# Turning rows two pairs ahead in the typed-score passes of a graph network

## Chip, cores and metric

The kernel runs on one core of a Trainium2 chip. The metric is the device time of one execution in microseconds (us); lower is better. TensorE (PE) multiplies and transposes, ScalarE (ACT) masks and copies, VectorE (DVE) does arithmetic and scans, GpSimd (POOL) gathers rows, SyncE (SP) issues the plain loads and stores. Each engine runs its own instructions in order, and semaphores tie the engines together.

## The reference, cut to what matters

Four graph layers follow each other on 50000 nodes of 128 features and 25000 edges, each as `x = x + layer(relu(layernorm(x)))`. Two of them score each edge by its type and are the place of the change:

```python
# layer 1, "hgt": 8 heads of 16, two edge types r
k_r = einsum('nhd,hde->nhe', k, a_rel[r])          # k, q, v are linear in h
score = sum(q[dst] * k_r[src], -1) * p_rel[r] * scale
e = where(edge_type == r, exp(score - segment_max(score, dst)), 0)
out += segment_sum(v_r[src] * e / segment_sum(e, dst)[dst], dst)

# layer 3, "cat": 4 heads of 32, four edge types
xj, xi = xt[et, src], xt[et, dst]                  # xt[t] = x @ W[t]
scores = leaky_relu(einsum('ehd,khd->ehk', concat(xi, xj), att_vectors), 0.2)
alpha = einsum('ehk,k->eh', scores, softmax(confounder_probs))
a = exp(alpha - segment_max(alpha, seg)[seg])      # seg = (type, dst)
out = segment_sum(xj * a / segment_sum(a, seg)[seg] * importance[et], dst) + ...
```

## The kernel before

The stages of the program are separate blocks that run one after another. The function `typed_scores` is one such block and is called twice: for hgt (tiles named `hgt_edge_*`) and for cat (`cat_edge_*`). The edges, sorted by destination, are cut into 196 tiles of 128. Two tiles make a *pair* (98 pairs, NP), and 7 pairs of hgt or 14 of cat make a *group*.

What happens to a pair i:

- GpSimd gathers its 256 source rows into `G` (one gather for each tile, four places of four tiles). SyncE loads the positions of the ends (`ep`) and the rows of the destinations' blocks (`q`).
- ScalarE, `masked(i)`: four activations at L1993 write the rows, each times a 0/1 column that picks the edge's type, to `hm` (three places).
- TensorE, `turn(i)`: four transposes at L2156 put `hm` into one bank `psT` (two banks in hgt, one in cat).
- ScalarE, `evict(i)`: one activation at L2001 copies the bank to `hT` (three places).
- TensorE: psQ at L2168 picks the destination rows with the one-hot tile `oh`, made by VectorE's `one_hot(i)`; psO at L2175 multiplies `hT` by the weights. psQ waits until `take(i-2)` is done, psO until `hT` of i is there.
- ScalarE, `output(i)`: copies of psO (and of psQ in hgt). VectorE, `take(i)`: products and sums that give the scores.

Once a group VectorE also works on all of the group's scores: `finish`, `up`, `down`, `add_up`, `fill_back` and `divide`, each at a fixed number of pairs behind (2, 3, 4, 6, 7, 8 in hgt; 2, 3, 5, 8, 10, 12 in cat), and in each iteration they stand ahead of `take`. `up` needs the transposed scores (psS, L2184, at L2089) and the group's mask tiles `mk`. SyncE loads the masks of a later group at L1956 right behind the stores of a finished group's statistics at L1963.

The order of all this is written out by hand. TensorE's loop, for i from 1, does psQ and psO of pair i-1 and then `turn(i)`. ScalarE's loop does `evict(i-1)`, `output(i-2)`, `masked(i+1)`:

```python
for i in range(NP + EXP + 1):
    if 0 <= i - 1 < NP:
        evict(i - 1)
    if 0 <= i - 2 < NP:
        output(i - 2)
    if i + 1 < NP:
        masked(i + 1)
```

Of the kernel before, what the change touches and what calls it, by code (L numbers as in the profile page):

```python
# [1884 lines left out]
def typed_scores(nc, K, hgt, V, EE):  # L1885
# [3 lines left out]
    NP = C // 2  # L1889
# [12 lines left out]
    with ExitStack() as ctx:  # L1902
# [27 lines left out]
        def out_of(i, t):  # L1930
            return psO[i % 2][:, t * WO:(t + 1) * WO] if hgt else psO[2 * (i % 2) + t][:, 0:WO]

        with nc.Block(no_gpsimd_drain=True) as block:
            @block.gpsimd
            def _(eng):
                for g in range(C // GS):
                    for t in range(GS):
                        c = g * GS + t
                        if t % 2 == 0 and c >= RG * GS:
                            eng.wait_ge(s.hm, (c - RG * GS) // 2 + 1)  # L1940
                        gather(eng, table, K.src_row[:, c:c + 1], G[:, g % RG, t, :], g_in[g % RG])
# [40 lines left out]
            @block.scalar  # L1982
            def _(eng):
                eng.preload_act_table(ACT.Exp)

                def masked(i):
                    g, k = divmod(i, 2)
                    eng.wait_ge(g_in[g % RG], 16 * GS * (g // RG + 1))
                    if i >= RM:
                        eng.wait_ge(s.turned, i - RM + 1)  # L1990
                    for t in range(2):
                        for j in range(2):
                            ins = eng.activation(hm[:, i % RM, t, j, :], G[:, g % RG, 2 * k + t, :], ACT.Relu,  # L1993
                                                 scale=pick[:, j, 2 * i + t:2 * i + t + 1])
                    ins.then_inc(s.hm, 1)

                def evict(i):
                    eng.wait_ge(s.turned, i + 1)
                    if i >= RT:
                        eng.wait_ge(s.made, i - RT + 1)  # L2000
                    eng.activation(hT[:, i % RT, :, :, :].rearrange("p t j q -> p (t j q)"), psT[i % NT][:, :], ACT.Copy).then_inc(s.hT, 1)  # L2001

                def output(i):
                    eng.wait_ge(s.made, i + 1)
                    if hgt:
                        if i >= 2:
                            eng.wait_ge(s.taken, i - 1)
                        eng.activation(qs[:, i % 2, :, :], psQ[i % 2][:, 0:2 * QW].rearrange("p (t w) -> p t w", t=2), ACT.Copy)
                        eng.activation(V[:, 2 * i:2 * i + 2, :], psO[i % 2][:, :].rearrange("p (t w) -> p t w", t=2)[:, :, D:2 * D], ACT.Copy
                                       ).then_inc(s.out, 1)  # L2010
                    else:
                        if i >= 3:
                            eng.wait_ge(s.taken, i - 2)
                        for t in range(2):
                            ins = eng.activation(ev[:, i % 3, t, :], out_of(i, t)[:, 0:W1], ACT.Copy,
                                                 scale=K.parity[:, 0, 2 * i + t:2 * i + t + 1])
                        ins.then_inc(s.out, 1)

                masked(0)
                for i in range(NP + EXP + 1):  # L2020
                    if 0 <= i - 1 < NP:
                        evict(i - 1)
                    if 0 <= i - 2 < NP:
                        output(i - 2)
                    if i + 1 < NP:
                        masked(i + 1)
                    g, k = divmod(i - EXP, PG)
                    if k == 0 and 1 <= g <= NG:
                        eng.wait_ge(s.to_exp, g)
                        eng.activation(er[:, :, :], er[:, :, :], ACT.Exp).then_inc(s.exped, 1)  # L2030
# [117 lines left out]
            @block.tensor  # L2148
            def _(eng):
                def turn(i):  # L2150
                    eng.wait_ge(s.hm, i + 1)
                    if i >= NT:
                        eng.wait_ge(s.hT, i - NT + 1)
                    for t in range(2):
                        for j in range(2):
                            mm = eng.transpose(psT[i % NT][:, (2 * t + j) * P:(2 * t + j + 1) * P], hm[:, i % RM, t, j, :], K.ident[:, :])  # L2156
                    mm.then_inc(s.turned, 1)

                turn(0)
                for i in range(1, NP + TURN + 1):  # L2160
                    j = i - 1
                    if j < NP:
                        eng.wait_ge(q_in[j % RQ], 16 * (j // RQ + 1))
                        eng.wait_ge(s.oh, j + 1)
                        if j >= 2:
                            eng.wait_ge(s.taken, j - 1)
                        for t in range(2):
                            mm = eng.matmul(psQ[j % 2][:, t * QW:(t + 1) * QW], oh[:, j % RO, t, :], q[:, j % RQ, t, :], start=True, stop=True)  # L2168
                        mm.then_inc(s.qx, 1)
                        eng.wait_ge(s.hT, j + 1)  # L2170
                        if j >= 2:
                            eng.wait_ge(s.out, j - 1)
                        for t in range(2):
                            for m in range(2):
                                mm = eng.matmul(out_of(j, t), hT[:, j % RT, t, m, :], weights[:, m, :], start=(m == 0), stop=(m == 1))  # L2175
                        mm.then_inc(s.made, 1)
                    if i < NP:
                        turn(i)
                    g, k = divmod(i - TURN, PG)
                    if k == 0 and 1 <= g <= NG:  # L2180
                        eng.wait_ge(s.sq, g)
                        if g >= 2:
                            eng.wait_ge(s.to_exp, g - 1)
                        eng.transpose(psS[0:ln, 0:P], sq[:, (g - 1) % 2, :], K.ident[:, :]).then_inc(s.scores_turned, 1)  # L2184
# [1018 lines left out]
```

## Time and profile before

| | us |
|---|---|
| median of 3 runs | 5739.47 |
| lowest, highest | 5731.22, 5757.27 |
| the profiled execution | 5724.63 |
| its span, first to last instruction | 5722.9 |
| busy: PE, DVE, ACT, POOL | 4600.6, 4263.1, 3435.5, 3222.6 |
| masks of hgt, first to last start (L1993) | 3945.1 to 4263.6 |
| masks of cat, first to last start (L1993) | 5005.8 to 5355.7 |

The page's busy shares are means over stages with different limits; what a change inside one pass is worth is read from that pass. In the rows below, PEld is TensorE's weight load, of which there is one for each matmul or transpose instruction: its starts show when TensorE issues, and the idle time in square brackets shows what it stood still for. "issue" in a bracket means that the profile shows no wait; it can stand where a semaphore wait was not recorded.

### The profile page before, as it was taken

The page shows a single profiled execution, that of the slowest core. Times are in us where ns is not written, and L with a number is a line of the kernel's source. Part 1 is how long each engine was busy: PE and PEld are TensorE (multiplying, and loading weights), DVE is VectorE, ACT ScalarE, POOL GpSimd, SP SyncE. Part 2 cuts the span into 40 slices and gives each one's busy share as a digit, 9 for nine tenths or more (in the row PEclk, how much of TensorE's full clock was granted, in tenths as well). Part 3 has the DMA queues.
Part 4 walks back from the last instruction along what each step waited for, and adds up shares of the span by engine and source line. Part 5 has one row for each costly group of instructions (what it writes and reads, how often), then busy time and mean ns, then how long its engine had stood idle before and what let it go on. Part 6 is the DMA issues. An engine that isn't in the chain of part 4 may idle for free. (4 is left out here: it accounts for less than half of the span.)

```text
span 5722.9 us, 103069 instructions
## 1 busy us (share of the span) xinstructions
PE 4600.6 (80%) x28203; PEld 3939.8 (69%) x28203; DVE 4263.1 (74%) x16158; ACT 3435.5 (60%) x9440; POOL 3222.6 (56%) x3003
## 2 busy tenths in 40 slices
PE   4999999999986979969969879776976757688565
PEld 3777777777765968959959778544766746466465
DVE  4678888779985877968868778784767857567654
ACT  1677777777755867858848668544763436566300
POOL 0777777766666636636456366124633366455276
PEclk6999999999997989979989989756997879899755
DMA  2999876655544645636546445586654557645222
GB/s 72 173 196 204 204 205 209 196 195 192 188 155 110 146 97 129 144 78 147 125 97 147 104 118 148 150 250 172 150 112 134 169 150 212 167 107 114 56 83 77
DMA packets 1111724, 841.45 MB, mean 147 GB/s; under 512 B 210586, under 2 KB 1063678, under 8 KB 1110832
## 3 DMA queue, kind: packets, MB, share of 16 engines
q1 hardware_dynamic: 1030852, 706.29, 46.2%
q0 software_dynamic: 77040, 128.08, 10.3%
q8 instruction: 236, 3.87, 0.3%
q14 instruction: 332, 2.72, 0.2%
q10 hardware_dynamic: 3264, 0.50, 0.1%
HBM read 390.83 MB, written 448.11 MB: 147 GB/s over the span
## 5 line engine op out<-in xcount | busy, mean ns | idle before, releaser
L777 POOL DMA_INDIRECT gat_G<-table,k_src_row x980 | 1052.5, 1074 | 515.4 <-PE gat_psE L1595 280.2
L1355 DVE SCALAR_TENSOR_TENSOR gat_Gw<-gat_own,gat_al,gat_Gw 128x128 f32<-128x128 f32 x1960 | 553.2, 338 | 126.2 <-ACT gat_Gw L1488 104.2
L1594 PE MATMUL gat_psG<-gat_ends_at,gat_Gw 128*128 128x128 f32 x3920 | 616.9, 281 | 31.4 <-issue 19.4
L1488 ACT ACTIVATE gat_Gw<-gat_G,gat_al 128x128 f32<-128x128 f32 x1960 | 611.8, 404 | 25.1 <-issue 16.6
L1594 PEld LDWEIGHTS gat_psG<-gat_ends_at,gat_Gw 128*128 128x128 f32 x3920 | 528.9, 196 | 43.3 <-issue 24.9
L1606 PE MATMUL gat_psZ<-gat_aggT,t_gat_wh 128*128 128x256 f32 x1960 | 522.5, 390 | 14.6 <-ACT gat_hT L1503 12.8
L467 POOL TENSOR_TENSOR nodes_rstd<-nodes_var,k_half 128x14 f32<-128x14 f32 x138 | 361.0, 2616 | 287.2 <-DVE nodes_var L533 276.9
L1496 ACT ACTIVATE gat_aggT<-gat_psG 128x512 f32<-128x512 f32 x490 | 292.5, 597 | 221.9 <-PE gat_psE L1595 114.1
L1595 PE MATMUL gat_psE<-gat_ends_at,gat_wex 128*128 128x128 f32 x1960 | 384.9, 279 | 0.0
L1606 PEld LDWEIGHTS gat_psZ<-gat_aggT,t_gat_wh 128*128 128x128 f32 x1960 | 337.6, 192 | 50.8 <-ACT gat_aggT L1496 12.4
L702 ACT ACTIVATE nodes_rows<-nodes_psR 128x396 f32<-128x396 f32 x528 | 263.5, 499 | 135.2 <-PE nodes_psR L623 82.3
L1503 ACT ACTIVATE gat_hT<-gat_psZ,t_gat_bias 128x256 f32<-128x256 f32 x490 | 234.1, 478 | 122.8 <-PE gat_psZ L1607 63.1
L1595 PEld LDWEIGHTS gat_psE<-gat_ends_at,gat_wex 128*128 128x128 f32 x1960 | 303.9, 196 | 0.0
L777 POOL DMA_INDIRECT nodes_xg<-in_x,first_dst_tm x196 | 199.4, 1018 | 174.7 <-issue 174.7
L1607 PE MATMUL gat_psZ<-gat_aggE,t_gat_ewT 128*128 128x256 f32 x980 | 295.2, 383 | 0.0
L623 PEld LDWEIGHTS nodes_psR<-t_ident_v,nodes_hTa 128*128 128x128 f32 x1584 | 231.9, 200 | 75.7 <-issue 10.3
L777 POOL DMA_INDIRECT cat_edge_G<-table,k_src_row x196 | 198.1, 1011 | 144.6 <-ACT cat_edge_hm L1993 104.9
L2960 POOL DMA_INDIRECT out<-cat_sums_rows,k_node_tm x196 | 201.4, 1027 | 103.3 <-issue 60.7
L777 POOL DMA_INDIRECT hgt_edge_G<-table,k_src_row x196 | 189.2, 965 | 124.4 <-ACT hgt_edge_hm L1993 75.5
L1619 PEld LDWEIGHTS gat_psR<-t_ident_v,gat_hT 128*128 128x128 f32 x1568 | 237.2, 191 | 20.2
L2175 PE MATMUL cat_edge_psO<-k_cat_wu,cat_edge_hT 128*128 128x296 f32 x784 | 223.1, 428 | 33.5 <-issue 19.8
L777 POOL DMA_INDIRECT gcn_G<-table,k_src_row x196 | 188.0, 959 | 104.8 <-issue 48.8
(667 smaller groups left out, 14010.9 us busy)
## 6 DMA issues: line engine op xcount, KB each, us to landing
table<-nodes_rows SPq DMA_DIRECT2D x660, 198.0 KB
table<-nodes_n SPq DMA_DIRECT2D x396, 192.0 KB
gat_own<-table SPq DMA_DIRECT2D x490, 132.0 KB
table<-gat_rows SPq DMA_DIRECT2D x392, 132.0 KB
nodes_x<-in_x SPq DMA_DIRECT2D x132, 192.0 KB
out<-nodes_x_out SPq DMA_DIRECT2D x132, 192.0 KB
gat_ex<-in_ex_pad SPq DMA_DIRECT2D x70, 336.0 KB
gat_G<-table,k_src_row POOLq DMA_INDIRECT x980
```

The lines of the kernel that those rows point to most:

```text
L467: eng.tensor_tensor(rstd[:, k % 3, :], var[:, k % 3, :], K.half[:, 0:M], ALU.pow).then_inc(s.pow, 1)
L702: eng.activation(rows[:, l - 1, b % 2, :, :], wide(psR[l % 2], T, ROWW), ACT.Copy).then_inc(s.rows_out, 1)
L777: eng.indirect_dma_start(to, None, table, bass.IndirectOffsetOnAxis(ap=index, axis=0)).then_inc(sem, 16)
L1355: ins = eng.scalar_tensor_tensor(Gw[:, i % RS, t, h, :], own[:, i % RO, t, 0:D], al[:, g % 2, 1, a:a + 1], Gw[:, i % RS, t, h, :], ALU.mul ...
L1488: ins = eng.activation(Gw[:, i % RS, t, h, :], G[:, g % RG, 2 * k + t, 0:D], ACT.Copy, scale=al[:, g % 2, 0, a:a + 1])
L1496: eng.activation(aggT[:, i % RA, :, :, :].rearrange("p t h q -> p (t h q)"), psG[i % 2][:, :], ACT.Copy).then_inc(s.aggT, 1)
L1503: eng.activation(hT[:, i % RA, :], psZ[:, 0:2 * P], ACT.Identity if last else ACT.Relu, bias=K.gat_bias[:, l:l + 1]).then_inc(s.hT, 1)
L1594: eng.matmul(o[:, h * P:(h + 1) * P], Gw[:, i % RS, t, h, :], ends_at[:, i % RS, t, :], start=True, stop=True)
L1595: mm = eng.matmul(psE[i % 2][:, t * P:(t + 1) * P], wex[:, g % 2, c, :], ends_at[:, i % RS, t, :], start=True, stop=True)
L1606: eng.matmul(o, K.gat_wh[:, l, h, :], aggT[:, i % RA, :, h, :], start=(h == 0), stop=False)
L1607: eng.matmul(o, K.gat_ewT[:, l, :], aggE[:, i % RA, :, :].rearrange("p t q -> p (t q)"), start=False, stop=True).then_inc(s.mixed, 1)
L1619: mm = eng.matmul(o, of, K.ident_v[:, l + 1, :], start=True, stop=True)
```

## The change

The first two `turn`s, and the first two `masked`s, come ahead of the loops. In TensorE's loop `turn(i)` becomes `turn(i + 1)`. ScalarE's loop becomes `evict(i)`, `output(i - 2)`, `masked(i + 2)`. Buffers, waits and the work itself are as they were. It holds for both passes.

```diff
                 masked(0)
+                masked(1)
                 for i in range(NP + EXP + 1):
-                    if 0 <= i - 1 < NP:
-                        evict(i - 1)
+                    if i < NP:
+                        evict(i)
                     if 0 <= i - 2 < NP:
                         output(i - 2)
-                    if i + 1 < NP:
-                        masked(i + 1)
+                    if i + 2 < NP:
+                        masked(i + 2)
...
                 turn(0)
+                turn(1)
                 for i in range(1, NP + TURN + 1):
...
-                    if i < NP:
-                        turn(i)
+                    if i + 1 < NP:
+                        turn(i + 1)
```

TensorE at the start of the hgt pass, before. psT0 and psT1 are the two banks that the rows are turned into, psQ and psO the two products of a pair; x4 is four instructions in a row.

```order
L2156 MATMUL hgt_edge_psT0<-k_ident,hgt_edge_hm 128x128 x4
L2168 MATMUL hgt_edge_psQ0<-hgt_edge_q,hgt_edge_oh 128x144 x2
L2175 MATMUL hgt_edge_psO0<-k_hgt_kv,hgt_edge_hT 128x256 x4
L2156 MATMUL hgt_edge_psT1<-k_ident,hgt_edge_hm 128x128 x4
L2168 MATMUL hgt_edge_psQ1<-hgt_edge_q,hgt_edge_oh 128x144 x2
L2175 MATMUL hgt_edge_psO1<-k_hgt_kv,hgt_edge_hT 128x256 x4
```

The same place after:

```order
L2157 MATMUL hgt_edge_psT0<-k_ident,hgt_edge_hm 128x128 x4
L2157 MATMUL hgt_edge_psT1<-k_ident,hgt_edge_hm 128x128 x4
L2170 MATMUL hgt_edge_psQ0<-hgt_edge_q,hgt_edge_oh 128x144 x2
L2177 MATMUL hgt_edge_psO0<-k_hgt_kv,hgt_edge_hT 128x256 x4
L2157 MATMUL hgt_edge_psT0<-k_ident,hgt_edge_hm 128x128 x4
L2170 MATMUL hgt_edge_psQ1<-hgt_edge_q,hgt_edge_oh 128x144 x2
```

Pair 1 is turned into psT1 ahead of psQ and psO of pair 0, and between psO of pair 0 and psQ of pair 1 stands now the turn of pair 2. From there on the kinds of rows alternate as before, each turn one pair further on.

ScalarE at the start of the hgt pass, before (hm is `masked`, hT is `evict`, qs and values are `output`):

```order
L1993 ACTIVATE hgt_edge_hm<-hgt_edge_G,k_m2 128x128 x8
L2001 ACTIVATE hgt_edge_hT<-hgt_edge_psT0 128x512
L1993 ACTIVATE hgt_edge_hm<-hgt_edge_G,k_m2 128x128 x4
L2001 ACTIVATE hgt_edge_hT<-hgt_edge_psT1 128x512
L2008 ACTIVATE hgt_edge_qs<-hgt_edge_psQ0 128x288
L2009 ACTIVATE hgt_edges_values<-hgt_edge_psO0 128x256
L1993 ACTIVATE hgt_edge_hm<-hgt_edge_G,k_m2 128x128 x4
L2001 ACTIVATE hgt_edge_hT<-hgt_edge_psT0 128x512
```

And after:

```order
L1993 ACTIVATE hgt_edge_hm<-hgt_edge_G,k_m2 128x128 x8
L2001 ACTIVATE hgt_edge_hT<-hgt_edge_psT0 128x512
L1993 ACTIVATE hgt_edge_hm<-hgt_edge_G,k_m2 128x128 x4
L2001 ACTIVATE hgt_edge_hT<-hgt_edge_psT1 128x512
L1993 ACTIVATE hgt_edge_hm<-hgt_edge_G,k_m2 128x128 x4
L2001 ACTIVATE hgt_edge_hT<-hgt_edge_psT0 128x512
L2008 ACTIVATE hgt_edge_qs<-hgt_edge_psQ0 128x288
L2009 ACTIVATE hgt_edges_values<-hgt_edge_psO0 128x256
```

The output of pair 0 moved behind the eviction of pair 2 and the masks of pair 3 (the third hm row); before, it stood behind the eviction of pair 1. The instructions of VectorE, GpSimd and SyncE stand in the same order as before.

## Rows read from the trace of the kernel before

**Rows 1.** Windows, steady hgt and cat: length, busy (count) by engine, PEclk, DMA share, GB/s

```profile
3975.00:4265.00 290.00, 272.23 (x1499) 228.71 (x1497) 202.61 (x648) 219.17 (x662) 164.43 (x170) 1.00 0.63 142
5030.00:5355.00 325.00, 289.78 (x1496) 226.09 (x1495) 246.58 (x834) 217.52 (x659) 175.28 (x172) 1.00 0.51 105
```

**Rows 2.** Waits, 4020:4250 (hgt), 5072:5350 (cat): total us, times, longest

```profile
PEld hgt_edge_psO L2175 <- issue: 28.3, 69, 1.3
...
PEld cat_edge_psO L2175 <- ACT cat_edge_hT L2001: 16.8, 39, 0.4
```

**Rows 3.** Timeline, hgt, weight loads: start, length, instruction, count [idle before]

```profile
4114.69 1.59 PEld L2175 LDWEIGHTS hgt_edge_psO<-k_hgt_kv,hgt_edge_hT 128*128 128x128 f32 x8 [0.41 <-issue]
4116.31 0.57 PEld L2156 LDWEIGHTS hgt_edge_psT<-k_ident,hgt_edge_hm 128*128 128x128 f32 x4
4116.86 0.55 PEld L2168 LDWEIGHTS hgt_edge_psQ<-hgt_edge_q,hgt_edge_oh 128*128 128x128 f32 x4
```

**Rows 4.** Timeline, cat, weight loads

```profile
5161.39 0.52 PEld L2168 LDWEIGHTS cat_edge_psQ<-cat_edge_q,cat_edge_oh 128*128 128x128 f32 x4 [1.28 <-issue]
...
5168.60 1.79 PEld L2175 LDWEIGHTS cat_edge_psO<-k_cat_wu,cat_edge_hT 128*128 128x128 f32 x8 [0.43 <-ACT cat_edge_hT L2001]
5170.45 0.61 PEld L2156 LDWEIGHTS cat_edge_psT<-k_ident,cat_edge_hm 128*128 128x128 f32 x4
5171.03 0.53 PEld L2168 LDWEIGHTS cat_edge_psQ<-cat_edge_q,cat_edge_oh 128*128 128x128 f32 x4
...
5175.55 0.52 PEld L2168 LDWEIGHTS cat_edge_psQ<-cat_edge_q,cat_edge_oh 128*128 128x128 f32 x4 [1.00 <-issue]
```

**Rows 5.** Timeline, hgt, ScalarE: the copy to hT

```profile
4126.52 0.60 ACT L2001 ACTIVATE hgt_edge_hT<-hgt_edge_psT 128x512 f32<-128x512 f32 x1 [0.79 <-issue]
```

**Rows 6.** Timeline, hgt, VectorE: take's last, divide's first, the take behind; a plain pair

```profile
4115.81 0.41 DVE L2054 TENSOR_REDUCE hgt_edge_sq<-hgt_edge_prod 128x16 f32<-128x256 f32 x1
...
4116.39 0.42 DVE L2120 TENSOR_REDUCE hgt_edge_es<-hgt_edge_er 112x128 f32<-112x256 f32 x1
...
4118.70 0.42 DVE L2049 TENSOR_TENSOR hgt_edge_prod<-hgt_edge_psO,hgt_edge_qs 128x256 f32<-128x256 f32 x1
...
4130.84 0.42 DVE L2049 TENSOR_TENSOR hgt_edge_prod<-hgt_edge_psO,hgt_edge_qs 128x256 f32<-128x256 f32 x1 [1.98 <-issue]
```

**Rows 7.** Timeline, cat, VectorE: a plain take; finish and up, first and behind

```profile
5169.14 0.35 DVE L2063 SCALAR_TENSOR_TENSOR cat_edges_values<-cat_edge_psO,k_parity,cat_edge_ev 128x128 f32<-128x128 f32 x1 [1.65 <-issue]
...
5170.55 0.73 DVE L2080 TENSOR_TENSOR cat_edge_sj<-cat_edge_si,cat_edge_sj 128x560 f32<-128x560 f32 x1
...
5173.97 0.33 DVE L2059 TENSOR_TENSOR cat_edge_part<-cat_edge_psQ,k_m 128x160 f32<-128x160 f32 x1
...
5175.59 0.70 DVE L2089 TENSOR_TENSOR cat_edge_er<-cat_edge_psS,cat_edge_mk 112x512 f32<-112x512 f32 x1
...
5177.78 0.32 DVE L2059 TENSOR_TENSOR cat_edge_part<-cat_edge_psQ,k_m 128x160 f32<-128x160 f32 x1
```

**Rows 8.** Timeline, hgt, SyncE's queue: stores of statistics, mask loads

```profile
4086.74 8.47 SPq L1963 DMA_DIRECT2D hgt_stats<-hgt_edge_ends  x16
4095.25 5.08 SPq L1956 DMA_DIRECT2D hgt_edge_mk<-hgt_masks  x8
...
4108.71 6.91 SPq L1963 DMA_DIRECT2D hgt_stats<-hgt_edge_ends  x16
4115.67 4.75 SPq L1956 DMA_DIRECT2D hgt_edge_mk<-hgt_masks  x8
```

**Rows 9.** Timeline, hgt, VectorE: the first instruction of up, in two groups

```profile
4102.62 0.42 DVE L2089 TENSOR_TENSOR hgt_edge_er<-hgt_edge_psS,hgt_edge_mk 112x256 f32<-112x256 f32 x1 [1.90 <-DMA hgt_edge_mk<-hgt_masks]
...
4123.51 0.42 DVE L2089 TENSOR_TENSOR hgt_edge_er<-hgt_edge_psS,hgt_edge_mk 112x256 f32<-112x256 f32 x1 [0.81 <-PE hgt_edge_psS L2184]
```

**Rows 10.** Gathers of hgt: their group (busy, mean ns, idle); one of the start

```profile
L777 POOL DMA_INDIRECT hgt_edge_G<-table,k_src_row x188 | 181.5, 965 | 115.3 <-ACT hgt_edge_hm L1993 75.5 <-issue 39.9
...
3942.55 0.95 POOL L777 DMA_INDIRECT hgt_edge_G<-table,k_src_row  x1 [0.30 <-issue]
```

## The prediction

> **What bounds the kernel now.** I read the windows of the two stretches first, then the waits, then the instructions of single pairs in order of time on TensorE, ScalarE, VectorE and the DMA queue of SyncE. In both passes TensorE is the busiest engine: 272 of 290 us in the hgt stretch and 290 of 325 us in the cat stretch, at a granted clock of 1.00, with ScalarE and VectorE at 67 to 76% [rows 1]. TensorE has a regular hole: in 230 us of the hgt pass the first weight load of psO stood idle 69 times, 28.3 us in all, and the cat pass shows the same against hT [rows 2]. The hole is 0.41 us in a pair of hgt [rows 3] and 0.43 us in a pair of cat [rows 4].
>
> The pair in detail. hgt: psO is issued over 4116.31 - 4114.69 = 1.62 us, the turn over 4116.86 - 4116.31 = 0.55, psQ over 0.55, then the hole of 0.41: a period of 3.13 [rows 3]. cat: 1.85 for psO, 0.58 for the turn, 0.53 for psQ and 0.43 of hole, together 3.39 [rows 4]. The hole is the eviction: the turn of pair j must end and ScalarE must copy it to hT (0.60 us) before psO(j), and psQ(j), the only work between them, is shorter than that. Without the hole the periods would be 2.72 and 2.96.
>
> The stages follow each other in one program on one core, so a microsecond off a pass is one off the span. The profiled execution took 5724.6 us (span 5722.9); the median of the three runs is 5739.5, 14.9 above, inside their spread. I work out the gain in the trace and take it off the median. About 0.5% of it, 29 us, is what counts as a change here.
>
> **What the change removes.** With turn(j) issued one pair earlier, the copy to hT lies beside the whole of psQ(j-1) and psO(j-1), so the hole goes. A pass has 98 pairs (196 gathers, two to a pair), and I take 95, since the first three stand in the start-up. hgt: 95 x 0.41 = 39 us. cat: 95 x 0.43 = 41 us. Nothing is added: the number of transposes, copies and masks is the same. ScalarE's row order is the same in the steady part, only the pair that each row serves moves; it now waits 0.79 us before each copy [rows 5], so it keeps about 0.79 - 0.41 = 0.38 a pair. That is the cover for its three calls, and it is enough. Two buffers, hm and hT, have three places each and still release in time: masked(i+2) waits for turn(i-1), evict(i) for psO(i-3).
>
> **What is late next: VectorE.** psQ(j+2) waits for take(j). The path from the end of psO(j) through the next turn, eviction, output and take is unchanged, but the time until psQ(j+2) shrinks by the hole. hgt: a take ends at 4115.81 + 0.41 = 4116.22 [rows 6], and the psQ it allows starts at 4116.86 [rows 3]: 0.64 us of slack, 0.23 after. VectorE's spare time in a pair was 1.98 [rows 6], about 2.06 with the overlap of instructions that stand back to back, and is 1.65 after. Every seventh pair carries divide, 4118.70 - 4116.39 = 2.31 us [rows 6]: 2.31 - 1.65 - 0.23 = 0.43 of new stall, against none before. The other steps of hgt fit in 1.65. Thirteen divides: 6 us back.
>
> cat is worse, since its steps work on 28 tiles. Spare time in a pair is 1.65, 1.75 with the overlap [rows 7], and 1.32 after. Finish takes 5173.97 - 5170.55 = 3.42 and up 5177.78 - 5175.59 = 2.19 [rows 7]. Before, finish delays take by 3.42 - 1.75 = 1.67 and psQ stalls for 1.00 [rows 4], so the slack is 0.67; after, 0.24. Of such a stall 0.43 cost nothing, as psO would have waited anyway. Exposed before: finish 0.57, up 2.19 - 1.75 = 0.44, divide 1.28 - 0.43 = 0.85 [rows 4], together 1.9 in 14 pairs. After: finish 3.42 - 1.32 - 0.24 = 1.86; up adds 2.19 - 1.32 = 0.87; down is eaten, as VectorE catches up in the plain pair before it; add-up and fill, of up's size, add about 0.6 together; divide goes from 1.28 by the two losses of 0.43 to 2.14. Sum 5.5. So 3.6 us more in a group, six groups: 22 us back. cat nets 41 - 22 = 19.
>
> **And the masks of hgt.** SyncE issues a group's 16 stores of statistics and 8 mask loads in one row, 4108.71 to 4120.42, 11.7 us [rows 8], and `up` on VectorE needs the last mask: it starts at 4123.51 [rows 9], 14.8 after the first store. In the group before, the row took from 4086.74 to 4100.33 (13.6) and up waited until 4102.62 [rows 8, 9]: a mask lands 2.29 us after the last issue ends. So 11.7 + 2.3 = 14.0 is needed, and 14.8 were there. That stretch holds five holes, 2.05 us, and gets back one divide stall: 14.8 - 2.05 + 0.43 = 13.2. The mask is 0.8 late; slack takes 0.23; 0.6 a group of stall. A row of 13.6 costs 2.5. I take 0.65 over 11 groups, near the ordinary row: 7 us (nothing if the row shortens by 0.8, 27 if all rows are long). hgt nets 39 - 6 - 7 = 26, less 1 for the small transpose of the scores that stood in a hole: 25.
>
> **Sum.** 25 + 19 = 44 us: 5724.6 - 44 = 5681 in the profiled execution, 5739.5 - 44 = 5695 as median.
>
> **Rivals.**
> 1. *The whole hole is won*: VectorE and the masks hide. 5739.5 - 80 = 5660. For it: VectorE is at 76% at most [rows 1]. Against: the stalls of 1.00 and 1.28 are already there [rows 4].
> 2. *The gathers become the bound of hgt.* A gather takes 0.965 on average [rows 10] and the next one follows 0.30 later [rows 10], so two need 2.53 in a period of 2.72: spare, but little. If a gather grew by 0.3, two would take 3.13 and hgt would win nothing: 5739.5 - 19 = 5720. Against it: a gather of the start, with VectorE idle, took 0.95 [rows 10], so VectorE's work has added next to nothing. The Trainium skill (SBUF — State Buffer, section "Who interferes with whom") says that GpSimd and VectorE share a port pair, that a copy or tensor_scalar of VectorE in a two-port mode holds it for the whole instruction, and that GpSimd cannot write a DMA's descriptors meanwhile; by that rule, with one such instruction against each gather, this rival would hold. The trace disagrees so far, 0.95 against 0.965.
> 3. *The wait only moves from psO to psQ.* The slack of 0.23 us in each pair is thin. If output came 0.4 later, because ScalarE's copy stands ahead of it in the queue, every psQ would wait what psO waited: no change, 5739. Against: the copy starts when the turn ends, as before, and ScalarE has 0.38 to spare.
> 4. *Slower: the masks rule hgt.* Place: `up`, and behind it take, psQ and the next row of SyncE. If the denser loads made the row and the landing longer, each microsecond over 13.4 is a microsecond a group. The two passes lose their gain from 13.4 + (39 - 6 + 19)/11 = 18 us of row and landing on; at 20 us it is 22 us slower, 5761. For it: rows of 13.6 exist [rows 8]. Against: 18 is 2 us above the longest seen with its landing.
>
> **How the numbers follow.** Forecast 0.70, its own range 5680 to 5715 (masks from 0 to 27, or the cat stalls wrong by 8). Rival 1 0.10, rival 2 0.08, rival 3 0.07, rival 4 0.05. The runs of one kernel spread by 26 us, so I widen to 5668 to 5724, which leaves out most of rivals 1, 3 and 4. Faster by over 0.5% (below 5711): nine tenths of the forecast, all of rival 1, a little of 2: 0.75. Within 0.5%: the rest of the forecast, rivals 2 and 3: 0.20. Slower: 0.05.
>
> **What would show it.** In the changed profile psO's weight loads should follow psQ without the idle 0.41 and 0.43, and ordinary pairs should start 2.72 and 2.96 apart. The stalls should stand before psQ, released by VectorE's take: about 0.4 in hgt after divide, 1.9 and 2.1 in cat after finish and divide. `up` of hgt should name the mask DMA in most groups. hgt should last about 25 and cat about 19 less. Wrong if psQ waits in every pair (rival 3), if ScalarE's masks wait for gathers (rival 2), or if up waits several microseconds in each group (rival 4).

## The result, and the profile after

The changed kernel took 5765.7 us (median of 10 runs, 5757.4 to 5783.3) where the kernel before took 5735.5 (10 runs, 5728.5 to 5757.3). The ratio is 1.0051, with a 95% interval of 1.0036 to 1.0066: slower by about 30 us, where 44 us less were forecast.

The profiled execution took 5783.4 us. From the first mask's start to the last mask's end, hgt lasted 3964.3 to 4320.0, 355.7 us (before 319.0), and cat 5069.5 to 5413.4, 343.9 us (before 350.3). So hgt lost 37 and cat won 6 in these two traces, together the 30 us of the medians. The two profiled executions differ by 59 us; the rest lies outside the passes (hgt began 19 us later, ahead of any changed instruction, and the stretch between the passes took 8 us more) and is spread between executions.

The windows of the steady parts (length, busy time and count of PE, PEld, DVE, ACT, POOL, then PEclk, DMA share, GB/s), to lay beside [rows 1]:

```profile
4010.00:4295.00 285.00, 233.26 (x1263) 203.70 (x1262) 175.36 (x557) 182.70 (x557) 149.17 (x158) 0.93 0.58 130
5110.00:5410.00 300.00, 268.90 (x1408) 212.07 (x1408) 234.54 (x793) 204.69 (x621) 166.81 (x164) 0.98 0.54 109
```

In hgt TensorE fell from 94% busy to 82%, and its granted clock from 1.00 to 0.93. The waits of that stretch of hgt (total us, times, longest), beside [rows 2]:

```profile
POOL hgt_edge_G L777 <- ACT hgt_edge_hm L1993: 98.7, 43, 4.0
ACT hgt_edge_hT L2001 <- PE hgt_edge_psT L2157: 81.2, 38, 3.9
PEld hgt_edge_psQ L2170 <- issue: 58.4, 25, 3.3
```

The wait of psO is gone. In its place psQ waits 25 times, up to 3.3 us each, and ScalarE waits up to 3.9 us for a turn. One of these stalls in order of time; first TensorE's weight loads (start, length, instruction, count, idle before):

```profile
4117.03 1.61 PEld L2177 LDWEIGHTS hgt_edge_psO<-k_hgt_kv,hgt_edge_hT 128*128 128x128 f32 x8
4118.66 0.58 PEld L2157 LDWEIGHTS hgt_edge_psT<-k_ident,hgt_edge_hm 128*128 128x128 f32 x4
4119.21 0.55 PEld L2170 LDWEIGHTS hgt_edge_psQ<-hgt_edge_q,hgt_edge_oh 128*128 128x128 f32 x4
4119.69 1.61 PEld L2177 LDWEIGHTS hgt_edge_psO<-k_hgt_kv,hgt_edge_hT 128*128 128x128 f32 x8
4121.32 0.58 PEld L2157 LDWEIGHTS hgt_edge_psT<-k_ident,hgt_edge_hm 128*128 128x128 f32 x4
4124.88 0.98 PEld L2170 LDWEIGHTS hgt_edge_psQ<-hgt_edge_q,hgt_edge_oh 128*128 128x128 f32 x4 [2.99 <-issue]
4125.77 2.83 PEld L2177 LDWEIGHTS hgt_edge_psO<-k_hgt_kv,hgt_edge_hT 128*128 128x128 f32 x8
```

Then ScalarE's copies to hT in the same place:

```profile
4116.75 0.60 ACT L2001 ACTIVATE hgt_edge_hT<-hgt_edge_psT 128x512 f32<-128x512 f32 x1 [0.33 <-issue]
4122.68 0.60 ACT L2001 ACTIVATE hgt_edge_hT<-hgt_edge_psT 128x512 f32<-128x512 f32 x1 [3.60 <-PE hgt_edge_psT L2157]
4124.89 0.60 ACT L2001 ACTIVATE hgt_edge_hT<-hgt_edge_psT 128x512 f32<-128x512 f32 x1
```

And GpSimd's gathers:

```profile
4119.34 0.97 POOL L777 DMA_INDIRECT hgt_edge_G<-table,k_src_row  x1 [0.47 <-issue]
4120.62 0.94 POOL L777 DMA_INDIRECT hgt_edge_G<-table,k_src_row  x1 [0.30 <-issue]
4125.27 0.94 POOL L777 DMA_INDIRECT hgt_edge_G<-table,k_src_row  x1 [3.71 <-ACT hgt_edge_hm L1993]
```

The ordinary pair is now short: from psO at 4117.03 to psO at 4119.69 it is 2.66 us without the hole of [rows 3], and a prompt copy waits 0.33 where it waited 0.79 [rows 5]. But the turn of 4118.66, whose last transpose started at 4119.20, is copied only from 4122.68 on. Before, 90 of the 92 copies from the seventh pair on started 0.31 us behind the last transpose (the other two 0.55 and 1.20); here it is 3.5. TensorE goes on for one more psQ, psO and turn, runs out of work at 4121.9 and stands until the late copy, output and take have passed. Then it works at the lower of its two clocks, 1.2 of 2.4 GHz (granted 0.50, so psO takes 2.83 for 1.61), as the window of 4125 to 4128 shows:

```profile
4125.00:4128.00 3.00, 3.00 (x9) 2.64 (x10) 1.59 (x6) 2.52 (x9) 2.12 (x3) 0.50 0.34 90
```

The times at which the trace records TensorE's signals show that it is the signal that is late, not the turn. Those of psO, turn, psQ, psO and turn, whose last matmuls had started at 4118.66, 4119.20, 4119.68, 4121.32 and 4121.86, all came between 4122.60 and 4122.87. In the steady hgt pass there are 20 such bursts (three to five signals, each within 0.15 us of the next); they hold 85 of the 108 late signals that the trace recorded. Of the others 18 came singly, while a gather ran or within 0.1 us of its end, and up to 2.6 us late.

### The profile page after: what moved, and what is told of

Read it like the earlier page. It is cut to its first block and busy times, and to the rows that moved or that the text cites. A ratio compares the mean times of both kernels' runs of the same rounds, so it can differ in the third digit from the quotient of the medians.

```text
span 5781.7 us, 103069 instructions
## 1 busy us (share of the span) xinstructions
PE 4618.1 (80%) x28203; PEld 3967.7 (69%) x28203; DVE 4264.3 (74%) x16158; ACT 3430.7 (59%) x9440; POOL 3212.0 (56%) x3003
## 3 DMA queue, kind: packets, MB, share of 16 engines
q14 instruction: 332, 2.72, 0.2%
## 5 line engine op out<-in xcount | busy, mean ns | idle before, releaser
L1594 PE MATMUL gat_psG<-gat_ends_at,gat_Gw 128*128 128x128 f32 x3920 | 615.7, 280 | 32.6 <-issue 26.3
L1488 ACT ACTIVATE gat_Gw<-gat_G,gat_al 128x128 f32<-128x128 f32 x1960 | 611.8, 404 | 24.6 <-issue 16.4
L472 POOL DMA_INDIRECT row_of<-first_slot_row_tm,k_node_tm x196 | 209.5, 1069 | 59.8 <-issue 59.8
```

The source lines that it names most:

```text
L1488: ins = eng.activation(Gw[:, i % RS, t, h, :], G[:, g % RG, 2 * k + t, 0:D], ACT.Copy, scale=al[:, g % 2, 0, a:a + 1])
L1594: eng.matmul(o[:, h * P:(h + 1) * P], Gw[:, i % RS, t, h, :], ends_at[:, i % RS, t, :], start=True, stop=True)
```

## The experiments

They ran on several chips, on which the kernel before took 5744 to 5814 us; each ratio is to the kernel before on the same chip. Pass times are of one profiled execution each, first mask to end of last mask; "single run" means one execution, without an interval. A copy, of the 92 from the seventh pair on, is called late when it starts over 0.6 us behind the last transpose of its turn; signals are those of turn, psQ and psO that the trace recorded from the seventh turn of hgt on, and late ones come over 0.6 us behind their last matmul.

| kernel | ratio (95%) | hgt us | cat us | late copies in hgt (over 2 us) | signals in hgt, late |
|---|---|---|---|---|---|
| before | 1 | 319.0 | 350.3 | 1 (0) | 112, 4 |
| changed | 1.0051 (1.0036 to 1.0066) | 355.7 | 343.9 | 42 (36) | 212, 108 |
| e1 new order in cat only | 0.9998 (0.9985 to 1.001) | 323.2 | 357.8 | 4 (0) | 117, 14 |
| e3 TensorE pauses | 1.0021 (1.0010 to 1.0033) | 335.8 | 346.8 | 23 (5) | 183, 55 |
| e4 TensorE waits for psO | 1.0088 (1.0073 to 1.0103) | 372.0 | 353.9 | 35 (24) | 196, 78 |
| e5 hgt without gathers | single run | 287.1 | 359.0 | 0 | 278, 1 |
| e6 half the gathers | single run | 304.7 | 340.7 | 0 | 219, 2 |
| e13 three of four | single run | 300.5 | 351.5 | 16 (2) | 193, 29 |
| e7 short rows | single run | 357.8 | 346.2 | 44 (33) | 192, 105 |
| e8 plain loads | single run | 343.0 | 341.3 | 18 (11) | 278, 6 |
| e12 old order, more gathers | single run | 444.9 | 352.0 | 29 (21) | 184, 86 |
| e14 changed again | 1.0067 (1.0047 to 1.0088) | 359.9 | 355.2 | 44 (35) | 208, 110 |
| e9 old order, no gathers | 0.9957 (0.9944 to 0.9970) | 310.4 | 345.0 | 0 | 276, 0 |
| e10 new order, no gathers | 0.9882 (0.9855 to 0.9909) | 284.7 | 327.7 | 0 | 278, 1 |
| e15 GpSimd waits once | 1.0013 (0.9995 to 1.0031) | 325.6 | 336.1 | 64 (9) | 186, 112 |
| e16 GpSimd waits twice | 0.9991 (0.9974 to 1.0008) | 322.8 | 335.5 | 67 (13) | 183, 101 |
| e17 cat only, GpSimd waits | 0.9990 (0.9977 to 1.0003) | 322.7 | 339.7 | 2 (0) | 118, 12 |

**Which pass loses?** Theory A at this point: TensorE's signals come late because it runs without a pause. A part of e1's edit, against the changed kernel:

```diff
-                    if i < NP:
-                        evict(i)
+                    e = i if not hgt else i - 1
+                    if 0 <= e < NP:
+                        evict(e)
...
-                    if i + 1 < NP:
-                        turn(i + 1)
+                    if i + (not hgt) < NP:
+                        turn(i + (not hgt))
```

> The new order in the cat pass alone; the hgt pass has the order of the kernel before. Theory A (late signals: where TensorE runs in hgt without a pause, the signals of its finished matmuls reach ScalarE some 3 us late, and that costs the hgt pass 37 us) expects the hgt pass back at 318 us, the cat pass at 343 to 346 against 350, the whole at 5727 to 5733 where the kernel before has 5735, ratio 0.998 to 1.000. Theory B (the loss lies in no pass: the profiled run of the changed kernel was also 19 us late when hgt began) expects a time between the two kernels, 5745 to 5755.

Measured 0.9998: the loss goes when hgt gets its old order back. The interval (0.9985 to 1.001) overlaps theory A's 0.998 to 1.000 and leaves out B's times (which would be 1.002 or more). But hgt took 323.2 for the expected 318, and cat did not get better here: 357.8 for the expected 343 to 346. What cat wins is not steady. In the ten traces that have the new order in cat with all its gathers and no added wait, the pass took 340.7 to 359.0, 349.6 on average, against 350.3 and 352.0 in the two traces of the old order that are unchanged there (before, e12). The time goes with the late copies of cat: 14 of 92 in the shortest of the ten, 28 in the longest, none in the old order. So the gain of cat, too, goes with late signals, in half of these traces all of it.

**Does a pause of TensorE help?** e3 and e4 add one wait each ahead of psQ.

```diff
+                    if hgt:
+                        eng.wait_ge(s.turned, min(i + 1, NP))        # e3
...
+                    if hgt and j >= 1:
+                        eng.wait_ge(s.made, min(j, NP))              # e4
                     if j < NP:
                         eng.wait_ge(q_in[j % RQ], 16 * (j // RQ + 1))
```

> The changed kernel, and in hgt TensorE waits each pair until its own last turn has signalled, so that it stands still once in a pair. Theory A (late signals need an unbroken run) expects no eviction of a turn later than 0.5 us behind it in the steady part, pairs of 2.66 plus the pause of 0.3 to 0.45, that is 2.95 to 3.1 us, an hgt pass of 305 to 318 and a whole of 5718 to 5732. Theory C (the loop over two pairs, turn, eviction, output, product and back to psQ, is itself too long, and the late eviction is only its trace) expects the pause to come on top of the waits or to vanish in them: hgt pass 355 to 370, whole 5765 to 5780, and waits of 3 us at psQ as in the changed kernel.

> The changed kernel, and in hgt TensorE waits ahead of psQ of a pair until its own psO of the pair before has signalled. Where that signal is prompt (0.39 us behind the last matmul of psO, by the trace) it comes while the turn of 0.54 still runs, and the wait costs nothing; where it is late TensorE stops at once, not two pairs later. Theory A expects waits of about 0.6 to 1.2 us in place of those of 2.5 to 3.3, some 20 to 40 of them, an hgt pass of 290 to 315 and a whole of 5705 to 5730. Theory C expects no change against the changed kernel: 355 and 5766.

Theory A missed both times. With the pause there are still 23 late copies and 335.8 us (theory C, with 355 us or more, missed as well), and e4 is slower than the changed kernel, where A expected it faster and C the same: a TensorE that stops at once only waits for its own late signal. The row of its waits at psQ (us, times, longest; the releaser named is the semaphore that came last, and has nothing to do with it):

```profile
PEld hgt_edge_psQ L2172 <- DMA t_ox<-table: 56.7, 18, 3.9
```

So theory A falls: a TensorE that stands still does not let its signals out.

**Without gathers.** In the changed kernel's own trace there was a hint. At the end of hgt TensorE ran from 4291.0 to 4311.4 with no stop over 0.2 us, across the last gather, and from 4298 on every copy started 0.31 us behind the last transpose of its turn. One row of GpSimd (the last gather) and two of ScalarE:

```profile
4299.50 0.94 POOL L777 DMA_INDIRECT hgt_edge_G<-table,k_src_row  x1 [0.30 <-issue]
```

```profile
4306.36 0.60 ACT L2001 ACTIVATE hgt_edge_hT<-hgt_edge_psT 128x512 f32<-128x512 f32 x1 [0.33 <-PE hgt_edge_psT L2157]
4309.02 0.60 ACT L2001 ACTIVATE hgt_edge_hT<-hgt_edge_psT 128x512 f32<-128x512 f32 x1 [0.33 <-PE hgt_edge_psT L2157]
```

```diff
-                for g in range(C // GS):
+                for g in range(RG if hgt else C // GS):
...
-                    eng.wait_ge(g_in[g % RG], 16 * GS * (g // RG + 1))
+                    if g < RG or not hgt:
+                        eng.wait_ge(g_in[g % RG], 16 * GS * (g // RG + 1))
```

> The changed kernel without the gathers of the hgt pass beyond its first 16 tiles: the other tiles are computed from the rows of the first, so this part of the computation is left out. Theory A in its plain form (an unbroken run of TensorE is enough to make its signals late) expects late evictions as often as in the changed kernel, about 20, and an hgt pass of 340 to 355. Theory A2 (signals come late only while gathers run: in the last nine pairs of hgt, after the gathers, TensorE ran 20 us unbroken and every signal was prompt) expects none, pairs of 2.66 throughout but for a few waits behind VectorE's work per group, and an hgt pass of 275 to 290.

No late copy, pairs of 2.66, hgt 287.1: inside A2's range, and the plain form of A is out.

**Fewer gathers.** e6 leaves out every second one (`if not hgt or t % 2 == 0 or g < RG:` ahead of `gather`), e13 every fourth (`t < 3`).

> The changed kernel with every second gather of the hgt pass left out behind the first 16 tiles (the odd tiles are computed from old rows, so that part of the computation is left out). Theory A2 (the signals of TensorE come late while GpSimd issues gathers one behind the other: two of 1.25 us in a pair of 2.66 leave it 0.15 us) expects with one gather a pair, 1.25 of 2.66, no eviction more than 0.6 us behind its turn in the steady part and an hgt pass of 284 to 295. If any gather at all is enough, about half of the late signals stay and the pass lies at 310 to 330.

> The changed kernel with every fourth gather of hgt left out behind the first 16 tiles (a quarter of the tiles is computed from old rows, so that part of the computation is left out). Two of 1.25 us in a pair of 3.12 left GpSimd 0.62 us a pair in the old order, without a late signal; here 1.88 of 2.66 leave it 0.78. If the pause decides, no eviction is more than 0.6 us behind its turn in the steady part and hgt takes 285 to 305. If the count of gathers decides, some 20 late ones stay and hgt takes 315 to 335.

e6: no late copies, as expected; its pass is 10 us longer than expected, in part because `up` waited for its masks (25.8 us in 9 waits, against 19.3 in e5); what the rest comes from is not shown. e13 lies between its two cases: 16 late copies but only 2 over 2 us, and its 300.5 us are inside the range of the pause alone. A mean pause of 0.78 us was not enough to keep all signals prompt (three gathers followed each other there at 1.25 to 1.3 us), so neither form of the rule was right.

**Issuing or traffic?** e7 gathers 32 of 128 numbers of a row (`G[:, g % RG, t, 0:32]`), e8 loads as many rows with plain transfers of SyncE (the main line of its edit):

```diff
+                        eng.dma_start(G[:, g % RG, 2 * k + t, :], table[(2 * i + t) * P:(2 * i + t + 1) * P, :]).then_inc(p_in[g % RG], 16)
```

> The changed kernel with as many gathers in hgt, but of 32 of the 128 numbers of a row behind the first 16 tiles (the rest of each tile keeps old rows, so that part of the computation is left out). Theory D (it is the issuing: the descriptors that GpSimd writes, one for a row) expects late evictions as in the changed kernel, 15 or more of over 2 us, and an hgt pass of 335 to 365. Theory T (it is the traffic: the bytes that the gathers move) expects next to none and 284 to 295.

> The changed kernel with the gathers of hgt behind the first 16 tiles replaced by plain transfers of as many rows, issued by SyncE (the rows are not the ones that the reference takes, so that part of the computation is left out). Theory D (the issuing on GpSimd) expects prompt signals and an hgt pass of 284 to 300, if SyncE's queue, with two more transfers of some 0.45 us in a pair, doesn't itself come late. Theory T (the bytes) expects late evictions as in the changed kernel and 335 to 365.

e7 is the changed kernel again: 44 late copies, 357.8 us with a quarter of the bytes. In e8 the signals are prompt, 278 recorded and 6 late. The pass gained little, since SyncE's queue came late, as the expectation had warned. Its waits on ScalarE and VectorE:

```profile
ACT hgt_edge_hm L2006 <- DMA hgt_edge_G<-table: 62.0, 14, 8.6
DVE hgt_edge_er L2103 <- DMA hgt_edge_mk<-hgt_masks: 42.0, 10, 5.8
```

Its late copies stand behind these mask calls in ScalarE's queue. The DMA engines of e8 moved more packets than those of the changed kernel (61936 in 280 us of hgt against 46548 in 285). So it is the gathers as GpSimd issues them (theory D), not the bytes and not the count of packets. The Trainium skill (DMA: Bandwidth & Descriptors, section "SWDGE vs HWDGE vs iDMA") says that GpSimd builds a descriptor pair for each operation and appends it to rings that lie in SBUF. No run here shows these rings or counts the descriptors of a gather; e8 took away both GpSimd's work and the queue that its gathers go through, and which of the two matters was not separated.

**The old order with more gathers.** A positive control: a fifth gather to every four, into a tile that nobody reads (not shown: the spare tile, its semaphores and the waits for them at the end).

```diff
+                    if hgt and g >= RG:
+                        if g >= RG + 2:
+                            eng.wait_ge(x_in[g % 2], 16 * ((g - RG) // 2))
+                        gather(eng, table, K.src_row[:, c:c + 1], spare[:, g % 2, :], x_in[g % 2])
```

> The kernel before, in its old order, with a fifth gather to every four in hgt, into a tile that nobody reads: five of 1.25 us in two pairs of 3.12 leave GpSimd no pause. Theory A2 expects late evictions here too, where the old order had next to none: at least 10 that start over 0.6 us behind their turn, and an hgt pass of 335 to 370 in place of 319 to 323. If the pause of TensorE in each pair of the old order is what keeps its signals prompt, whatever GpSimd does, none are late, and the pass takes 319 to 328, the time that GpSimd needs for its gathers.

The old order then has 29 late copies and a pass of 444.9, far more than the 335 to 370 expected. One of its stalls shows that TensorE's standing still is no help. Its weight loads, then the copy, then the gathers:

```profile
4204.44 0.57 PEld L2165 LDWEIGHTS hgt_edge_psT<-k_ident,hgt_edge_hm 128*128 128x128 f32 x4
4204.98 0.55 PEld L2177 LDWEIGHTS hgt_edge_psQ<-hgt_edge_q,hgt_edge_oh 128*128 128x128 f32 x4
4210.63 3.00 PEld L2184 LDWEIGHTS hgt_edge_psO<-k_hgt_kv,hgt_edge_hT 128*128 128x128 f32 x8 [5.10 <-ACT hgt_edge_hT L2010]
```

```profile
4209.98 0.60 ACT L2010 ACTIVATE hgt_edge_hT<-hgt_edge_psT 128x512 f32<-128x512 f32 x1 [5.48 <-DMA fill<-gat_seq]
```

```profile
4206.05 0.95 POOL L777 DMA_INDIRECT hgt_edge_G<-table,k_src_row  x1 [0.31 <-issue]
4207.31 0.95 POOL L777 DMA_INDIRECT hgt_edge_spare<-table,k_src_row  x1 [0.30 <-issue]
4212.58 0.94 POOL L777 DMA_INDIRECT hgt_edge_G<-table,k_src_row  x1 [4.32 <-ACT hgt_edge_hm L2002]
```

TensorE had issued the turn by 4205.0 and the psQ behind it by 4205.5, and then did nothing; the turn's signal came at 4209.96, 1.7 us behind the end of the last gather at 4208.26. "DMA fill" in the copy's row is again a wrong name for a late signal of TensorE.

**What is the change worth without gathers?** Both orders with the cut of e5 in both passes, beside the changed kernel.

> The changed kernel itself, beside the next two on one chip: 1.003 to 1.007 of the kernel before, as first measured.

> The kernel before, without the gathers of both passes behind their first 16 tiles (the other tiles are computed from the rows of the first, so this part of the computation is left out). The old order had no late signals in hgt and none in cat, so every theory expects hardly a gain: 0.995 to 1.001 of the kernel before.

> The changed kernel, without the same gathers of both passes (the same part of the computation is left out). If the late signals behind GpSimd's gathers are all that turned the gain into a loss, the change is worth here what was forecast, 25 us in hgt and 19 in cat, or up to 36 in hgt as the run without gathers showed: 5680 to 5692 where the kernel before has 5735, 0.989 to 0.993 of the old order without gathers. If in cat the gain is lost to something else (VectorE's work at the group's end), the ratio to the old order without gathers stays at 0.993 to 0.996.

The changed kernel repeats its loss, and the old order gains 0.4% by the cut, most of it in the start-up of the two passes (7 us in hgt, 5 in cat). The quotient of the two cut kernels is 0.9882 / 0.9957 = 0.9925, in the expected 0.989 to 0.993 (against the kernel before e10 is below the 0.990 to 0.9925 that the expected times mean, by the cut's own gain). That is 43 us of 5800; by pass it is 310.4 - 284.7 = 25.7 in hgt and 345.0 - 327.7 = 17.3 in cat. The forecast had 25 and 19. The whole times alone are less sharp: the two intervals leave about 0.9895 to 0.9955 for the quotient, which reaches into the second case as well.

The hgt pass of the cut new order in a window, TensorE 94% busy at a granted clock of 0.99, and the cat pass of the cut new and of the cut old order (e10, e10, e9):

```profile
4015.00:4240.00 225.00, 212.30 (x1248) 188.37 (x1247) 171.89 (x553) 183.31 (x553) 0.00 (x0) 0.99 0.47 115
5050.00:5330.00 280.00, 253.45 (x1326) 201.03 (x1325) 226.16 (x761) 192.90 (x584) 0.00 (x0) 0.97 0.35 74
5080.00:5370.00 290.00, 258.04 (x1333) 201.24 (x1331) 222.52 (x751) 193.86 (x587) 0.00 (x0) 1.00 0.35 74
```

**Does the signal come out when GpSimd stops?** In the 20 bursts of the changed kernel the first signal came 0.92 to 1.35 us behind the end of the last gather, but in 16 of them TensorE had also run dry by then. e15 adds the first of the waits below to GpSimd, e16 both; TensorE stays as it is.

```diff
                         if t % 2 == 0 and c >= RG * GS:
                             eng.wait_ge(s.hm, (c - RG * GS) // 2 + 1)
+                            if c >= RG * GS + 6:
+                                eng.wait_ge(s.made, (c - RG * GS) // 2 - 2)
+                        elif c >= RG * GS + 6:
+                            eng.wait_ge(s.qx, (c - RG * GS) // 2 - 1)
```

> The changed kernel, whole; GpSimd's first gather of each pair also waits for the signal of the psO that TensorE has just ended (three pairs behind the pair whose place is free). With prompt signals that one comes together with the signal it waits for anyway, so it costs nothing. If the late signals come out about 1.1 us after the last gather ends, a GpSimd that stops as soon as one is late cuts the waits of 2.5 to 3.3 us to 1 to 1.5: hgt pass 300 to 325, cat 335 to 345, whole 0.994 to 1.000 of the kernel before. If GpSimd stops no sooner than it does now (its gathers are issued before the signal is due), nothing changes: 1.003 to 1.007.

> As the run beside it, and the second gather of each pair waits for the signal of the next psQ, which is due in the middle of the first gather. So GpSimd never issues more than one gather past a late signal. By the same reasoning the late ones are at most about 1.2 us late, hgt takes 290 to 315, cat 330 to 343, the whole is 0.991 to 0.998 of the kernel before. If the pauses cost GpSimd the rate it needs (2.5 of the 2.66 us of a pair), the pairs go at 2.9 to 3.1 with prompt signals and the whole is 0.998 to 1.002.

Most of the loss is gone (0.9991 and 1.0013 against 1.005 to 1.007), cat came to 336, inside both expected ranges, hgt only to 326 and 323, above them. So the waits of GpSimd help, as the first case of each run had it, but less than it said: e15 as a whole lies between its two cases, and e16 has the time of its second case without the prompt signals. Copies over 2 us late fell from 36 to 9 and 13, but small delays became the rule (64 and 67 late copies for 42). One burst of e16, TensorE's weight loads, then the copy, then the gathers:

```profile
4115.22 0.57 PEld L2161 LDWEIGHTS hgt_edge_psT<-k_ident,hgt_edge_hm 128*128 128x128 f32 x4
4115.87 0.54 PEld L2174 LDWEIGHTS hgt_edge_psQ<-hgt_edge_q,hgt_edge_oh 128*128 128x128 f32 x4
4116.35 1.61 PEld L2181 LDWEIGHTS hgt_edge_psO<-k_hgt_kv,hgt_edge_hT 128*128 128x128 f32 x8
4117.98 0.58 PEld L2161 LDWEIGHTS hgt_edge_psT<-k_ident,hgt_edge_hm 128*128 128x128 f32 x4
```

```profile
4117.43 0.60 ACT L2005 ACTIVATE hgt_edge_hT<-hgt_edge_psT 128x512 f32<-128x512 f32 x1 [1.67 <-PE hgt_edge_psT L2161]
```

```profile
4115.32 0.95 POOL L777 DMA_INDIRECT hgt_edge_G<-table,k_src_row  x1 [0.30 <-issue]
4118.08 0.95 POOL L777 DMA_INDIRECT hgt_edge_G<-table,k_src_row  x1 [1.81 <-DMA t_ox<-table]
```

The signal of the turn of 4115.22 came at 4117.40, 1.1 us behind the end of the last gather (4116.27), while TensorE ran on until 4118.5. The same holds in all 26 bursts of e16: TensorE was at work, and the first signal came 0.62 to 1.27 us behind the end of a gather. So the release goes with GpSimd's stop, not with TensorE running dry.

**A version for cat alone.** The old order in hgt, the new one in cat with both waits of e16.

> The whole computation: the hgt pass in the old order, the cat pass in the new one with GpSimd waiting for TensorE's signals at both gathers of a pair. In the two runs with such waits in both passes cat took 336 us, against 344 with the new order alone and 350 before; hgt in the old order takes 319 to 323. If the two simply add, the whole is 14 us under the kernel before, 0.996 to 0.999. If what cat won there came from the traces' spread (cat took 341 to 359 in the runs of the new order without such waits), it is 0.999 to 1.001.

0.9990 with an interval that holds 1: no gain that can be measured. No variant that computes the whole beat the kernel before.

## Why the prediction was wrong

- *The hole goes, pairs of 2.72 and 2.96.* The hole goes; the pairs are 2.66 and, in cat, 2.88, shorter than forecast by 0.06 and 0.08.
- *VectorE is late next in cat: 1.86 after finish, 0.87 after up, 0.6 for add-up and fill, 2.14 after divide.* That held. TensorE's weight loads of cat in the cut new order (e10):

```profile
5113.08 0.13 PEld L2187 LDWEIGHTS cat_edge_psS<-k_ident,cat_edge_sq 128*112 128x112 f32 x1 [0.67 <-DVE cat_edge_sq L2086]
5114.51 0.52 PEld L2171 LDWEIGHTS cat_edge_psQ<-cat_edge_q,cat_edge_oh 128*128 128x128 f32 x4 [1.30 <-issue]
5118.27 0.52 PEld L2171 LDWEIGHTS cat_edge_psQ<-cat_edge_q,cat_edge_oh 128*128 128x128 f32 x4 [0.86 <-issue]
5133.50 0.52 PEld L2171 LDWEIGHTS cat_edge_psQ<-cat_edge_q,cat_edge_oh 128*128 128x128 f32 x4 [0.81 <-issue]
5147.27 0.52 PEld L2171 LDWEIGHTS cat_edge_psQ<-cat_edge_q,cat_edge_oh 128*128 128x128 f32 x4 [2.14 <-issue]
```

  Finish costs 0.67 + 1.30 (the first part already at psS), up 0.86, add-up 0.81, divide 2.14: 5.8 a group for the 5.5 of the sum. The changed kernel has the same kinds of waits and its late signals beside them.
- *A granted clock of 1.00* was read from the old order, and the sum has no term for it in the new one. In the steady cat pass of e10 five spells at 0.50, behind the longer stalls, take 17 us; the old order has none, with or without gathers. At half speed they cost at most an estimated 8.5 us. The shorter pairs are worth 95 x 0.08 = 7.6 us the other way, so that 17.3 came out near 19 is partly luck.
- *The masks of hgt take back 7 us.* Undersized, as the waits of `up` and of psQ in e10's hgt pass show:

```profile
DVE hgt_edge_er L2091 <- DMA hgt_edge_mk<-hgt_masks: 16.6, 7, 3.3
PEld hgt_edge_psQ L2171 <- issue: 16.4, 18, 2.3
```

  Divide and masks together stop psQ for 16.4 us in 225 us, an estimated 20 in the whole pass, where 6 + 7 were reckoned; the shorter pair (95 x 0.06 = 5.7 us) made up for it, and hgt came out at 25.7.
- *"The path from the end of psO(j) through the next turn, eviction, output and take is unchanged"*, with a slack of 0.23 us. This is the step that failed. The order of the path is unchanged, but its first link, from the end of a matmul to the engine that waits for it, is no constant. It was 0.31 us in nearly every steady pair before, where GpSimd stood 3.13 - 2 x 1.25 = 0.63 us in each pair. With pairs of 2.66 there is 0.16 left, gathers follow each other four at a time in 20 places (before, never more than two), and most signals of TensorE stay behind until GpSimd stops: 42 of 92 copies were late, by up to 3.8 us. That it is GpSimd's gathers, e5, e6, e8 and e12 show; that 0.63 us is the pause that is needed they do not, as e13 had late signals with 0.78 on average. Measured against the gain of the cut orders this cost hgt an estimated 36.7 + 25.7 = 62 us. Up to an estimated 20 of them were lost at the lower clock, at which TensorE worked for 41 us in eleven spells. In cat it cost 17.3 - 6.4 = 11 by the one trace, and nearly all of the 17 by the mean of ten.
- *Rival 2, gathers as the bound,* was weighed by the wrong sign. I asked whether a gather gets longer; it did not, 949 ns on average against 965 in [rows 10]:

```profile
L777 POOL DMA_INDIRECT hgt_edge_G<-table,k_src_row x192 | 182.2, 949 | 159.1 <-ACT hgt_edge_hm L1993 110.5 <-issue 48.5
```

  The gathers did set the bound, through who else waits when they follow each other closely. The Trainium skill (SBUF — State Buffer, section "Who interferes with whom") says that TensorE and ScalarE never wait for another engine there. The trace agrees for TensorE's own work (psO 1.61 us long, 1.59 before); its signals came up to 3.5 us late all the same, and those who wait for TensorE go by its signals.
- *Rival 3, the wait moves from psO to psQ,* describes what is seen, but not in every pair: the wait stands at psQ 25 times in 285 us, in one pair of three on average. *Rival 4, the masks,* did not decide. The chance of 0.05 for slower rested on it alone and was too small, since every slack of the new order was thin (0.23 us) and an untested link lay in its loop.

What stays open is the path. The runs show that gathers issued by GpSimd with little pause hold TensorE's signals, and that most of these come 0.6 to 1.7 us behind its stop. Through what they pass was not measured, nor whether the recording of the trace, which loses signals in the same stretches, takes part in the delay.

## What to carry to other kernels

A hole on the busiest engine can be what keeps another engine's pace low enough; before closing it, reckon the spare time in a period of every engine that the pace drives, not only of those in the loop. Where GpSimd gathers are close to back to back, take the lag from a TensorE matmul to its reader from the trace in a stretch with and in a stretch without gathers. When a wait names a source that makes no sense, look at when the instruction ahead really ended.

## What the runs showed of the hardware

- Signals of TensorE that are held come out in a burst: five within 0.27 us, 0.06 apart in the smallest steps. The Trainium skill (TensorE: Matmul & The Clock Gate, section "The cost: per-tile semaphore tail") says that where every tile's matmul increments a semaphore on completion the increments serialize, at 26.3 ns each; by that five would take an estimated 0.13 us. The bursts are spread out too, at wider steps, and such a spread explains tenths of a microsecond, not the 3.5.
- GpSimd's issuing also thins the record: from the seventh pair of hgt on the trace holds 276 to 278 signals of TensorE without gathers and 112 to 219 with them. A missing record is not a late signal: before, 112 were recorded and one copy was late.
- A stall of TensorE of 3 us was followed by a spell at the lower clock (granted 0.50, psO 2.83 for 1.61), so a late signal can be paid twice. Not each is: the steady hgt pass of the changed kernel has eleven such spells and 25 waits at psQ.
